# Weight and x loads of the front in another order, score biases in two parts, squares of the last pass as float32r pairs

**Profile.** The page is one execution under the profiler, slowest core; times in us unless marked ns, Lnnn a source line. Parts: engine busy times, 40 slices in busy tenths (PEclk is TensorE's granted clock), DMA queues, the critical chain, the costliest instruction groups (busy, mean ns, idle before and its releaser), DMA issues.

```text
span 1760.9 us, 23336 instructions; the slowest of 8 cores (1749.7 to 1760.9 us)
## 1 busy us (share of the span) xinstructions
PE 1650.4 (94%) x6672; PEld 1196.8 (68%) x6672; DVE 1207.3 (69%) x1429; ACT 1164.4 (66%) x2015; POOL 2.5 (0%) x7
## 2 busy tenths in 40 slices
PE   6897999998998897899999999999899999999996
PEld 2674555664664654677888888886678888888864
DVE  2575888899889798366656665577755665567467
ACT  1464778889889788475756575577666566656453
POOL 0000000000000000000000000000000000000000
PEclk9898999999999998999999999999999999999998
DMA  7534330001201414324333333252152343233112
GB/s 210 155 108 132 88 86 21 16 16 46 84 22 40 133 48 132 96 72 133 96 100 80 111 95 97 72 180 66 40 174 77 93 118 99 82 89 107 31 52 96
DMA packets 83045, 158.21 MB, mean 90 GB/s; under 512 B 19412, under 2 KB 27620, under 8 KB 82920
## 3 DMA queue, kind: packets, MB, share of 16 engines
q1 hardware_dynamic: 80616, 152.53, 29.5%
q10 hardware_dynamic: 2304, 4.20, 0.8%
HBM read 131.36 MB, written 16.88 MB: 84 GB/s over the span
## 4 chain that ended last, share of the span: by engine, by line
PE 79%; DVE 7%; ACT 5%; issue 4%; DMA 3%; SPq 2%; ACTq 0%; DVEq 0%
PE psHa L867 13%; PE psHb L867 12%; PE psOb L883 12%; PE psOa L883 11%; PE psSa L745 3%; PE psUa L757 3%; PE psSb L745 3%; PE psUa L758 3%; PE psUb L757 2%; PE psUb L758 2%; PE psYb L800 2%; PE psYa L796 2%; DVE eB L1122 1%; ACT xr L1463 1%; ACT eA L1467 1%
## 5 line engine op out<-in xcount | busy, mean ns | idle before, releaser
L1122 DVE SCALAR_TENSOR_TENSOR eB<-eA,xr 128x1024 fp32r<-128x1024 f32 x256 | 310.7, 1223 | 45.9 <-ACT eA L1467 25.0
L867 PE MATMUL psHa<-zt,w1m 128*128 128x512 f32 x1024 | 245.6, 397 | 3.0 <-DVE r L1240 1.8
L867 PE MATMUL psHb<-zt,w1m 128*128 128x512 f32 x1024 | 244.3, 395 | 3.9 <-DVE sqf L1198 2.8
L1171 DVE SCALAR_TENSOR_TENSOR ht<-ht,hf 128x1024 fp32r<-128x1024 f32 x64 | 78.4, 1225 | 231.1 <-ACT ht L1537 231.1
L867 PEld LDWEIGHTS psHa<-zt,w1m 128*128 128x128 f32 x1024 | 194.0, 190 | 50.1 <-issue 4.1
L867 PEld LDWEIGHTS psHb<-zt,w1m 128*128 128x128 f32 x1024 | 192.3, 188 | 51.6 <-issue 6.3
L1440 ACT ACTIVATE w1t<-evb,z1cols 128x128 f32<-128x128 f32 x512 | 163.0, 390 | 15.3 <-DVE w1f L1105 15.2
L1463 ACT ACTIVATE xr<-psSa,Ub 128x1024 f32<-128x1024 f32 x128 | 143.4, 1121 | 43.5 <-PE psSa L745 41.1
L1507 ACT ACTIVATE hf<-evb,z1cols 128x128 f32<-128x128 f32 x500 | 158.5, 388 | 20.7 <-DVE ht L1171 20.7
L1463 ACT ACTIVATE xr<-psSb,Ub 128x1024 f32<-128x1024 f32 x128 | 143.4, 1120 | 21.3 <-PE psSb L745 16.0
L1519 ACT ACTIVATE w2A<-w2f 128x512 fp32r<-128x512 f32 x120 | 75.6, 630 | 118.4 <-DVE w2f L1161 117.5
(11 more groups left out here) (213 smaller groups left out, 2680.6 us busy)
## 6 DMA issues: line engine op xcount, KB each, us to landing
w1f<-w1p SPq DMA_DIRECT2D x64, 512.0 KB, 4.1
w2f<-w2p SPq DMA_DIRECT2D x128, 256.0 KB, 2.7
wqs<-wq SPq DMA_DIRECT2D x16, 512.0 KB, 8.4
xf<-xT SPq DMA_DIRECT2D x16, 512.0 KB, 4.9
wos<-woT SPq DMA_DIRECT2D x16, 512.0 KB, 4.6
xqb<-xT SPq DMA_DIRECT2D x32, 256.0 KB, 4.8
z1d<-xqb SPq DMA_DIRECT2D x32, 256.0 KB, 5.0
zt<-z1d SPq DMA_DIRECT2D x16, 512.0 KB, 5.5
```

Source lines behind the costliest of these rows:

```text
L867: mm = e.matmul(half_(h_bank(k), half), w, half_(z_(c, second), half), start=(c == 0 and second == 0), stop=(c == DC - 1 and second == 1))
L1122: e.scalar_tensor_tensor(eB[:, ss], eA[:, ss], -(CS - 1.0), xr[:, ss], op0=ALU.mult, op1=ALU.add).then_inc(v_eb)
L1171: e.scalar_tensor_tensor(h_(n % 8, 1), h_(n % 8, 0), -(CS - 1.0), hf[:], op0=ALU.mult, op1=ALU.add).then_inc(v_h)
```

**Starting point.**

- time before: 1761.79 us, median of 3 (1761.1 to 1763.21)
- the profiled execution: 1762.42 us; span of its slowest core 1760.9 us
- spans of the 8 cores: 1749.7 to 1760.9 us
- busy, slowest core: TensorE 1650.4 us (94%), VectorE 1207.3 (69%), ScalarE 1164.4 (66%)
- 19.0 to 51.0 us: TensorE 31.57 us busy, DMA 246 GB/s
- 51.0 to 64.4 us: TensorE 7.31 us busy, granted clock 0.73
- 152.0 to 170.0 us: TensorE 11.74 us busy, granted clock 0.69
- 1700.0 to 1732.0 us: TensorE 32.00 us busy, VectorE 16.41, ScalarE 17.13
- `last_lo` in the second half of the last loop (L1218): 0.68 us each; a centring (L1228) 0.58, a scaling (L1235) 0.52

**Reference program.**

```python
# x: 2048 x 1024 per core; 8 heads, head dim 256, key/value latent of rank 64
q = x @ Wq.T;  lat = x @ Wkv_down.T
k = lat @ Wk_up.T;  v = lat @ Wv_up.T
attn = softmax(q k^T / 16) v            # per head
x = layernorm(x + attn @ Wo.T)
even, odd = x[1:17:2], x[2:17:2]        # 16 tokens of the sequence
m1 = outer(even[:4], odd[:4]);  m2 = outer(even[4:], odd[4:])
h = gelu(x @ (W1 + scale * m1).T + b1)  # 4096 wide
x = layernorm(x + h @ (W2 + scale * m2).T + b2)
```

**Patch.** SyncE loads the key up map first, in 4 transfers instead of 16, without waiting for its clearing (VectorE now clears only the blocks that no load writes). The query weights have eleven slots instead of eight, and the first three pieces of x are loaded among them. ScalarE and VectorE split the first four pieces of x between the last steps of the weight map. The biases of the score exponentials are made in two parts: those of the first 12 columns (three token blocks) before attention, the other four in units 1 to 4; the first scores wait only for the first block's moved query halves. The value up map is also loaded in 4 transfers, and `b_map` begins at unit 6 instead of 3. Copies of the 16 special tokens move by a few units. In the last loop the squares of the second half go through TensorE as a float32r pair (a copy on ScalarE, a difference on VectorE), and the first half's variance, centring and scaling are placed one piece earlier, with two centrings a piece.

```diff
-BMAP = {3 + m * 57 // 32: m for m in range(32)}
+BMAP = {6 + m * 54 // 32: m for m in range(32)}
 # sync_program
-        e.dma_start(out=wkvf..., in_=wkvT...)
-        e.dma_start(out=wqs[:, 0:D], in_=wq[0:128, :])
-        e.wait_ge(v_zero, 1)
-        for fc in range(16):
-            e.dma_start(out=wkup[:, o:o + 64], in_=wku[fc * 128:(fc + 1) * 128, :])
-        for fc in range(1, 16):
-            if fc >= 8:
-                e.wait_ge(pe_A, 2 * ((fc - 8) // 4) + 2)
-            e.dma_start(out=wqs[:, (fc % 8) * D:...], in_=wq[fc * 128:(fc + 1) * 128, :])
+        for g in range(4):
+            load_up(wkup, wku, g, s_wku)
+        for fc in range(16):
+            if fc == 3:
+                e.dma_start(out=wkvf..., in_=wkvT...)
+            if fc in (7, 9, 11):
+                load_x((fc - 7) // 2)
+            if fc >= NWQ:                                  # NWQ = 11
+                e.wait_ge(pe_A, 2 * ((fc - NWQ) // 4) + 2)
+            e.dma_start(out=wqs[:, (fc % NWQ) * D:...], in_=wq[fc * 128:(fc + 1) * 128, :])
-        for n in range(7):
+        for n in range(3, 7):
             load_x(n)
...
-        for fc in range(16):
-            e.dma_start(out=wvup[:, o:o + 64], in_=wvu[fc * 128:(fc + 1) * 128, :])
+        for g in range(4):
+            load_up(wvup, wvu, g, s_wvu)
+        e.wait_ge(v_ub, 4)
 # tensor_program
+                if n == 15:
+                    spread_bias(0, P[5], 0, 12)
-        q_norm(15)
-        e.wait_ge(v_u, 2)
...
             if u == 0:
                 e.wait_ge(v_kB, 8)
                 e.wait_ge(a_qq, 48)
-                e.wait_ge(v_km, 1)
+                e.wait_ge(v_q2, 32)
+                e.wait_ge(v_ub, 2)
+            if u % 64 == 0:
                 for p in range(4):
-                    e.wait_ge(s_q2[p], 128)
-                e.wait_ge(v_ub, 2)
+                    e.wait_ge(s_q2[p], 32 * (qi + 1))
...
         scores(0)
         scores(1)
+        q_norm(15)
...
+            if u == 3:
+                spread_bias(1, P[6], 12, 16)
 # tensor_program, last_stats
-            e.wait_ge(a_sq2, 2 * DC * (NTB - 1) + i + 1)
-            e.matmul(psH[1][:, hs], onesD[:], squ(i % 2), ...)
+            if half == 0:
+                (as before)
+            else:
+                e.wait_ge(v_slo, d + 1)
+                for second in range(2):
+                    mm = e.matmul(psH[1][:, hs], onesR[:], sqpair_(i, second), ...)
 # vector_program
         for i in range(9):
             if i < 8:
                 a_copy(i)
             if i > 0:
                 a_second(i - 1)
+            if i >= 5:
+                split_x(i - 5)
-        for n in range(4):
-            split_x(n)
...
+                    if tb == NQB - 1:
+                        e.reduce_max(kmx[:], kpm[:], axis=AX.X).then_inc(v_km)
+                        half_sums(0, 0, 12)
+        bias_evict(0, P[5], 0, 12)
...
+            if u == 1:
+                q_max(15)
+                half_sums(1, 12, 16)
+            if u == 4:
+                bias_evict(1, P[6], 12, 16)
 # vector_program, last_lo
+            if half == 1:
+                e.wait_ge(a_shi, d + 1)
+                e.scalar_tensor_tensor(sqpair_(i, 1), sqpair_(i, 0), -1.0, squ(i % 2),
+                                       op0=ALU.mult, op1=ALU.add).then_inc(v_slo)
 # vector_program, last loop
-            if i == 11:
+            if i == 10:
                 last_var(0)
-            if 12 <= i <= 14:
-                for d in range(3 * (i - 12), min(3 * (i - 11), DC)):
-                    last_center(0, d)
-            if i == 14:
+            if 11 <= i <= 14:
+                last_center(0, 2 * (i - 11))
+                last_center(0, 2 * (i - 11) + 1)
+            if i == 15:
                 last_scale(0, 0)
-            if i == 15:
                 last_scale(0, 1)
-                last_scale(0, 2)
 # scalar_program, last_square
+            if half == 1:
+                e.wait_ge(a_sq2, 2 * DC * (NTB - 1) + i + 1)
+                e.activation(out=sqpair_(i, 0), in_=squ(i % 2), func=AF.Copy, scale=1.0).then_inc(a_shi)
```

More of the change, by code:

```diff
@@ L58 @@
     SPLIT_AT[64 * (NQB - 1) + (38, 45, 59)[_lc]] = (NQB - 1, _lc)
-BMAP = {3 + m * 57 // 32: m for m in range(32)}
-BTILE = {3 + (4 * i + 3) * 57 // 32 + 1: i for i in range(8)}
-WOLOAD = {3 + (2 * fc - fc % 4 - 4) * 57 // 32 + 1: fc for fc in range(4, 16)}
+BMAP = {6 + m * 54 // 32: m for m in range(32)}
+BTILE = {6 + (4 * i + 3) * 54 // 32 + 1: i for i in range(8)}
+WOLOAD = {6 + (2 * fc - fc % 4 - 4) * 54 // 32 + 1: fc for fc in range(4, 16)}
 ZLOAD = {max(8 * c + 10, 15): c for c in range(7)}
@@ L88, in extra_work @@
             vec += 1.8
-        if r in (8, 9):
-            vec += 1.8
+        if r in (9, 11):
+            vec += 2.1
         if r in (60, 62):
@@ L149, in ffn_order @@
     return out
+NWQ = 11
 LAST = (NTB * NG - 1) * DC
@@ L234, in build_nc @@
     VTB = sb(es_kv, "VTB", [128, KC * 65], F32R, "right")
-    wqs = sb(es_a, "wqs", [128, 8 * D], F32, "right")
+    wqs = sb(es_a, "wqs", [128, NWQ * D], F32, "right")
     wkup = sb(es_a, "wkup", [128, 16 * 128], F32, "right")
@@ L242, in build_nc @@
     QS = sb(es_kv, "QS", [128, H * T], F32R, "right")
+    A1 = sb(es_p, "A1", [128, DC * 512], F32R, "right")
+    A2 = sb(es_p, "A2", [128, DC * 512], F32R, "right")
+    wkvA = sb(es_p, "wkvA", [128, DC * 128], F32R, "right")
+    wkvB = sb(es_p, "wkvB", [128, DC * 128], F32R, "right")
+    kvf = sb(es_p, "kvf", [64, 512], F32, "right")
+    sqk = sb(es_p, "sqk", [128, 512], F32R, "right")
+    xf = sb(es_p, "xf", [128, 3 * 1024], F32, "right")
+    xA = sb(es_p, "xA", [128, 2 * DC * 512], F32R, "right")
+    sqp = sb(es_p, "sqp", [128, 512], F32R, "right")
     qpm = sb(es_p, "qpm", [2, 16], F32, "right")
@@ L250, in build_nc @@
     q2st = sb(es_p, "q2st", [128, 4 * 512], F32R, "right")
-    A1 = sb(es_p, "A1", [128, DC * 512], F32R, "right")
-    A2 = sb(es_p, "A2", [128, DC * 512], F32R, "right")
-    xA = sb(es_p, "xA", [128, 2 * DC * 512], F32R, "right")
     xB = sb(es_p, "xB", [128, 2 * DC * 512], F32R, "right")
[L255 to L260, removed]
     P = [ps(es_p, f"P{'abcdefgh'[i]}", [128, 512]) for i in range(8)]
@@ L347, in pair_, with sqpair_ @@
         return h_(i % 2, second)[:, 0:n]
+    def sqpair_(i, second):
+        return h_(2 + i % 2, second)[:, 0:512]
     def half_(t, half):
@@ L359, in build_nc @@
     s_par, s_wku, s_wkv, s_wvu = sem("s_par"), sem("s_wku"), sem("s_wkv"), sem("s_wvu")
-    s_wq = [sem(f"s_wq{i}") for i in range(8)]
+    s_wq = [sem(f"s_wq{i}") for i in range(NWQ)]
     s_xf = [sem(f"s_xf{i}") for i in range(3)]
@@ L393, in build_nc @@
         sem("a_ea"), sem("a_bt"), sem("a_us"), sem("a_u1"), sem("a_sq"), sem("a_m1"), sem("a_rs1"))
+    a_shi, v_slo = sem("a_shi"), sem("v_slo")
     a_o1, a_hi, v_lo, v_rl, pe_fl = sem("a_o1"), sem("a_hi"), sem("v_lo"), sem("v_rl"), sem("pe_fl")
@@ L402, in sync_program, with load_up @@
     def sync_program(e):
-        e.dma_start(out=wkvf[:].rearrange("p (c l) -> p c l", l=LR),
-                    in_=wkvT.rearrange("(c p) l -> p c l", p=128)).then_inc(s_wkv, 16)
-        e.dma_start(out=wqs[:, 0:D], in_=wq[0:128, :]).then_inc(s_wq[0], 16)
-        e.wait_ge(v_zero, 1)
-        for fc in range(16):
-            o = fc * 128 + 64 * ((fc // 2) % 2)
-            e.dma_start(out=wkup[:, o:o + 64], in_=wku[fc * 128:(fc + 1) * 128, :]).then_inc(s_wku, 16)
-        for fc in range(1, 16):
-            if fc >= 8:
-                e.wait_ge(pe_A, 2 * ((fc - 8) // 4) + 2)
[L413 to L418, removed]
+        def load_up(out, w, g, s):
+            o = g * 128 + 64 * (g // 2)
+            e.dma_start(out=out[:].rearrange("p (a r) -> p a r", r=512)[:, :, o:o + 64],
+                        in_=w.rearrange("(a b p) l -> b p a l", b=4, p=128)[g]).then_inc(s, 16)
         def load_x(n):
@@ L425, in load_x @@
                             "(c p) t -> p c t", p=128)).then_inc(s_xf[n % 3], 16)
+        for g in range(4):
+            load_up(wkup, wku, g, s_wku)
+        for fc in range(16):
+            if fc == 3:
+                e.dma_start(out=wkvf[:].rearrange("p (c l) -> p c l", l=LR),
+                            in_=wkvT.rearrange("(c p) l -> p c l", p=128)).then_inc(s_wkv, 16)
+            if fc in (7, 9, 11):
+                load_x((fc - 7) // 2)
+            if fc >= NWQ:
+                e.wait_ge(pe_A, 2 * ((fc - NWQ) // 4) + 2)
+            e.dma_start(out=wqs[:, (fc % NWQ) * D:(fc % NWQ + 1) * D],
+                        in_=wq[fc * 128:(fc + 1) * 128, :]).then_inc(s_wq[fc % NWQ], 16)
+        e.dma_start(out=b1s[:], in_=b1c).then_inc(s_par, 16)
+        e.dma_start(out=b2s[:], in_=b2c).then_inc(s_par, 16)
+        e.dma_start(out=sclcol[:], in_=bass.AP(tensor=scl.tensor, offset=scl.offset,
+                                               ap=[[0, 128], [1, 1]])).then_inc(s_par, 16)
         def move_q2(n):
@@ L529, in sync_program @@
         e.wait_ge(g_wv, 1)
```

(128 more changed lines are left out.)

**Outcome.** Faster: a run takes 0.9% less time than it did.

The changed kernel takes 1745.81 us (median of 16 executions, 1740.8 to 1870.01); the kernel before, run beside it, 1763.58 us. The ratio is 0.991 with a 95% interval of 0.9886 to 0.9933: faster by 0.9%, which is 16 us by the ratio and 18 us by the medians.

A forecast was written before the change was run, and what follows sets the result against it. TensorE was taken to bound the front and attention, VectorE the last 29 us. The sum was 1762 - 9 - 3 - 4 + 1 = 1747 us, range 1739 to 1755 us.

The forecast's parts named there:

- The passage into attention: Between queries and first scores: the wait for the last bound shrinks 3 us, the value up map's wait goes, counted 4.
- the three terms that the sum had: Front 9 us saved, passage into attention 3 and 4 us saved, last loop 1 us lost.
- The front: Start of the kernel: 9 us saved, from the 5.7 us wait for split x, gaps beside it, and an earlier start.
- the two or three microseconds counted for an earlier start: In the front's 9 us: two or three from the first weight product starting some 5 us sooner.
- strongest counter-case: Whole kernel: loads pace the weight map, front gains nothing, tail loses 4 us, attention's gain is swallowed; about 1764 us.
- The tail: Last loop: float32r pairs save TensorE 3 us, but VectorE gets eight more differences of about 0.68 us; 1 us lost.

**Why the prediction was right.**

The forecast was 1747 us within 1739 to 1755; the kernel took 1745.8 us instead of 1763.6. The main cause is that TensorE reaches the feed-forward part about 25 us sooner, by the mean of the eight cores, and 23.8 us of this come from three places. The passage into attention, from the last query product to the scores of unit 16, took 34.8 us instead of 43.2. The last quarter of attention, with the passage out of it, took 149.9 us instead of 158.4, because stores and loads of 16 special tokens no longer stood ahead of other loads in SyncE's order. The first query product came 6.9 us sooner. Two thirds of the 23.8 us were idle time of TensorE; the rest is less busy time, in part from a higher granted clock (in the latent 1.00 instead of 0.65). The last loop gave 1.7 us back, and the feed-forward part some more.

The mechanism of the three terms that the sum had was right, and they measured 6.9 + 8.4 - 1.7 = 13.6 us against 15 forecast. That the total came out as well is luck: a saving of 8.5 us that had no term was partly offset by a loss of about 5 us that had none either.

- **The front, forecast at 9 us.** Measured: 6.9 us to the first query product. The first weight product did start 3.8 us sooner (9.9 instead of 13.7 us, mean of the cores; forecast was some 5 us), but TensorE then waited 13.7 us for query weights, as 10 MB passed at 304 GB/s from 5 to 38 us with x among them. The last weight product came at 48.7 us instead of 49.0: the map did not end sooner, which the forecast's 46 to 50 us had allowed for, and the two or three microseconds counted for an earlier start were the over-sized piece. All of the gain came behind it: the latent began 3.3 us sooner and took 4.4 us instead of 8.0, as it no longer waited for x and its granted clock was 1.00. The forecast's strongest counter-case, that the loads pace the weight map and the front therefore gains nothing, was right in its first half only. (Its terms, no gain and 4 us lost in the tail, add up to 1766 us and not to its 1764.) With the old front put back, the first query product was at 62.8 us again. What the front is worth at the end is less sure: the mean span of the cores rose by only 2.5 us with the old front put back (two executions), and fell by 5 to 7 us in four executions with the new front alone in the kernel before, whose ratio over seven executions, 1.0009, shows no gain.
- **The passage into attention, forecast at 3 + 4 us.** Measured: 8.4 us. Both waits went as argued. With the old biases and the old loads of the value up map put back, the stretch took 44.2 us and the kernel 1752.8 us.
- **The tail, forecast at 1 us lost.** Measured: 1.7 us lost. The argument was that VectorE sets the end, so cheaper products on TensorE buy nothing while eight more differences of 0.68 us cost. VectorE's busy time from the last loop to the end rose from 49.8 to 54.4 us. With the old squares put back, the four cores whose granted clock was not lowered needed 71.1 us instead of 72.6. The forecast named VectorE alone; ScalarE, with 4.9 us of new copies, holds the chain for 6 us of the second half as well.
- **What the sum left out: the moved copies.** They were given no term. They are worth 8.5 us in their stages; moved alone in the kernel before they brought it to about 1754 us, and with the old order put back the changed kernel took about 1752 us. In the old order eight stores and four loads of the 16 special tokens, and SyncE's waits for them, stood ahead of the load of an operand of the feed-forward part. That load went out 8.9 us later, ScalarE waited 6.9 us for it in the last quarter of attention (8.5 us when the old order was put back), and the scores waited behind ScalarE. The profile before held that wait; the forecast did not look at the last quarter of attention. Nor was the move one of a few units only: the four loads went from unit 13 of the last token block to units 36 to 42.
- **What came back later, and stays partly open.** The stages up to the feed-forward part save 25 us with small ones counted, the tail costs 1.7, and yet the mean span fell by only 18.6 us (from 1755.6, over seven executions of the kernel before, to 1737.0, over the fourteen behind the ratio). So about 5 us went elsewhere on average. In the profiled execution the first token block of the feed-forward part took 550.0 us instead of 543.0. ScalarE's waits at its start, on the slowest core:

```profile
ACT zt L1482 <- DMA zt<-z1d: 8.3, 1, 8.3
ACT hf L1587 <- DMA z1d<-xqb: 6.4, 1, 6.4
```

  On the eight cores these were 5.3 to 8.4 and 2.5 to 6.4 us, on the kernel before 2.5 to 4.4 and 2.9 to 4.9 us. The last load of `zt`, the feed-forward part's operand, took 7.6 to 9.7 us from issue to landing instead of 4.8 to 6.7. With any one of the front, the passage or the copies undone, the block was back at 542.6 to 545.1 us, and that load took 6.0 to 8.6 us. That the eight cores now load in step and slow each other down fits this; it was not isolated, and the profile of the changed kernel is that of a single execution. Nor does every execution show it: with the old squares put back, an edit that touches nothing before the last loop, the block took only 538.9 to 546.2 us on the four cores whose granted clock was not lowered, which entered it within 3.4 us of each other; two of the other four entered some 65 us later. The cause stays open.

**What to carry to other kernels.**

An engine that issues all transfers in program order makes each small copy a matter of what stands behind it: look for waits on a load in every stage that the copies share with it, even where no engine computes on the copies. A stage's gain is read from that stage, but it must be followed to the end: 7 us gained in the front were worth 2.5 us at the end in one setting and 5 to 7 in another. Before work is moved from one engine to another, see which of them ends last there; the cheaper products of the last loop were paid for by VectorE, the engine that ends last there.

**What the runs showed of the hardware.**

The length of the first token block of the feed-forward part seems to go with how close together the two cores of a pair (0 and 1, 2 and 3, and so on) enter it, each counted from its own first instruction; that these first instructions fall at the same instant is assumed, no trace here shows it. In the changed kernel the pairs 0-1, 2-3 and 6-7 entered 1.1, 0.5 and 1.2 us apart and took 549 to 556 us; the pair 4-5, 2.1 us apart, took 542 and 547 us. With the old passage into attention put back the pair 6-7, 1.1 us apart, took 550 and 551 us, the three other pairs, 6 us and more apart, 541 to 546. One pair speaks against it: with the old copies put back 2-3 were 1.3 us apart and took 541 and 545 us. Two more, 1.5 and 1.6 us apart with the old squares and with the old copies put back, took 540 to 546 us. This is a pattern in a few single executions and not a cause shown. The Trainium skill, page "HBM Reference", section "Specifications (TRN2)", says that the two cores of a domain share its bandwidth. By that a pair would be the unit; the landing times above agree in direction, and no run here shows which cores share a domain.

A lower granted clock can hold for two cores of a die alone: in the profile of the new front put alone into the kernel before, cores 0 and 1 had a mean granted clock of 0.965 and 0.964, cores 2 and 3 of the same die 0.983 and 0.979.
